# The shared expert of a second batch at the tail of attention, its gate function gathered behind copied products, and gathers spread between scatters

### What does this kernel compute?

```python
x = x + _L0_xattn_ref(_layernorm(x), ctx_1024, ...)        # attention 0 (masked) and 1 (cross), ff 256-1024-256
x = x + _L0_ffn_ref(_layernorm(x), ...)                    # int8 product
x = x + _L1_xattn_ref(_layernorm(x), ctx_1024, ctx_1024, ...)   # attention 2
x = x + _L1_ffn_ref(_layernorm(x), ...)

def _L1_ffn_ref(x, router_w, gate_up_w, down_w, shared_gate_w, shared_up_w, shared_down_w):
    logits = jnp.einsum('btc,ec->bte', x, router_w)
    top_vals, top_idx = jax.lax.top_k(logits, 2)
    gates = jax.nn.sigmoid(top_vals)
    ...                                                    # w_full: the gates at each token's two experts
    gate, up = jnp.split(jnp.einsum('nc,ech->neh', xf, gate_up_w), 2, axis=-1)
    out_all = jnp.einsum('neh,ehc->nec', jax.nn.silu(gate) * up, down_w)
    moe = jnp.einsum('ne,nec->nc', w_full, out_all).reshape(Bb, Tt, C)
    sg = jnp.einsum('btc,sc->bts', x, shared_gate_w)       # shared expert, 512 wide
    su = jnp.einsum('btc,sc->bts', x, shared_up_w)
    shared = jnp.einsum('bts,cs->btc', jax.nn.silu(sg) * su, shared_down_w)
    return moe + shared
```

### Which lines change?

`EARLY_SHARED` goes from 1 to 2. The 16 gate and up products of batches 0 and 1 are placed half a step apart from `END[n] - 7` on; VectorE copies each out of its bank (`keep`), gates into attention weights that are no longer read, ups into `hid`. The gate function is applied in place to a whole batch, from `END[n] + 1.25` on, and multiplied into `hid` in VectorE from `END[n] + 1.5` on. The down products stand between the last attention's own later steps. In `experts` two batches are left, and GpSimd issues 25 gathers ahead and each of the other 22 behind a scatter.

```diff
-EARLY_SHARED = 1
+EARLY_SHARED = 2
@@ batch_order, n == NB - 1; e = END[n] + 4
-                for m, step in enumerate((1.5, 2.5, 3.75, 5.5)):
-                    place(e + step, ("gate", 0, m), ("up", 0, m))
-                for m, step in enumerate((1.75, 2.75, 4, 6)):
-                    place(e + step, ("swish", 0, m))
-                for m, step in enumerate((2.25, 3.25, 4.5, 6)):
-                    place(e + step, ("hid", 0, m))
-                for half in range(2):
-                    place(e + 6.25 + half / 2, ("down", 0, half, 0), ("down", 0, half, 1))
-                    place(e + 6.5 + half / 2, ("sadd", 0, half))
+                jobs = [(what, q, m) for q in range(EARLY_SHARED) for m in range(HT) for what in ("gate", "up")]
+                for i, job in enumerate(jobs):
+                    step = END[n] - 7 + i / 2
+                    place(step, job)
+                    place(step + 0.25, ("keep", *job))
+                for q in range(EARLY_SHARED):
+                    place(END[n] + 1.25 + q / 2, ("swish", q))
+                    place(END[n] + 1.5 + q / 2, ("hid", q))
+                for q, half, step, gap in ((0, 0, 1.5, 1), (0, 1, 2.5, 0.5), (1, 0, 3.75, 0.5), (1, 1, 5.5, 0.5)):
+                    place(e + step, ("down", q, half, 0), ("down", q, half, 1))
+                    place(e + step + gap, ("sadd", q, half))
@@ ScalarE
-                        p, m = at
-                        i = p * HT + m
-                        if i >= 2:
-                            read_done(act, ("up", (i - 2) // HT, (i - 2) % HT))
-                        read(("gate", p, m), (swish[:, i % 2, :],), ACT.Silu)
+                        p = at[0]
+                        read_done(act, ("gate", p, HT - 1))
+                        for g in held_gate[p]:
+                            ins = act.activation(g, g, ACT.Silu)
+                        ins.then_inc(swished, 1)
@@ VectorE
-                def hidden(p, m):
...
-                    left(dve.tensor_tensor(hid[p][:, m, :], bank_of(("up", p, m))[:, :], e, ALU.mult), ("up", p, m))
+                def keep(what, p, m):
+
+                    dst = gate_place(p, m) if what == "gate" else hid[p][:, m, :]
+                    left(dve.tensor_copy(dst, bank_of((what, p, m))[:, :]), (what, p, m))
+
+                def hidden(p):
+
+                    dve.wait_ge(swished, p + 1)
+                    read_done(dve, ("up", p, HT - 1))
+                    for m in range(HT):
+                        ins = dve.tensor_tensor(hid[p][:, m, :], hid[p][:, m, :], gate_place(p, m), ALU.mult)
+                    ins.then_inc(hid_ready, 1)
@@ experts: GpSimd
-                for s in range(TILES):
-                    if s >= ROWS_SEM and s % 2 == 0:
-                        c, i = divmod((s - ROWS_SEM) // 2, QT + HT)
-                        if i < QT:
-                            pool.wait_ge(y_read, c * QT + i + 1)
-                        else:
-                            pool.wait_ge(sg_done, min((c + 1) * HT + i - QT + 2, LATE * HT))
+                for s in range(AHEAD):
+                    i = s - ROWS_SEM
+                    if 0 <= i < QT:
+                        pool.wait_ge(y_read, i + 1)
+                    elif QT <= i < QT + 2 * (HT - 1) and i % 2 == 0:
+                        pool.wait_ge(sg_done, HT + 2 + (i - QT) // 2)
+                    elif 0 <= i - QT - 2 * (HT - 1) < QT:
+                        pool.wait_ge(y_read, QT + 1 + i - QT - 2 * (HT - 1))
                     rows(s)
                 pool.wait_ge(rows_out, 16 * B)
                 for s in range(TILES):
...
+                    if AHEAD + s < TILES:
+                        rows(AHEAD + s)
```

More of the change, by code:

```diff
@@ L319, in jobs_read @@
 def jobs_read(kind, *at):
-    read_by_act = {"hT": "turn", "aT": "attT", "relu": "ff1", "swish": "gate"}
+    read_by_act = {"hT": "turn", "aT": "attT", "relu": "ff1"}
     if kind in read_by_act:
@@ L334, in jobs_read @@
         return "dve", [("down", *at)]
-    if kind == "hid":
-        return "dve", [("up", *at)]
+    if kind == "keep":
+        return "dve", [tuple(at)]
     return "dve", []
@@ L431, in build @@
         hid = [ff_h[:, HT * p:HT * (p + 1), :] for p in range(EARLY_SHARED)]
+        held_gate = [[w_qkv[:, 0:2, :, :, :].rearrange("p a w k n -> p (a w k n)")[:, 0:HT * S]],
+                     [w_qkv[:, 0:2, :, :, :].rearrange("p a w k n -> p (a w k n)")[:, HT * S:],
+                      w_o[:, 0:2, :, :].rearrange("p a k n -> p (a k n)")]]
         w_ff2 = mask0[:, QT:2 * QT, :].rearrange("p a s -> p (a s)").rearrange("p (k n) -> p k n", k=FT)
@@ L522, in build @@
         shared_in = sem("shared_in")
+        swished = sem("swished")
+        hid_ready = sem("hid_ready")
         NORMS = 7
@@ L1092, in _ @@
                 for kind, *at in ORDER:
+                    if kind == "keep":
+                        continue
                     p = at[0] % B
@@ L1139, in _ @@
                     elif kind == "down":
-                        read_done(pe, ("up", p, HT - 1))
+                        pe.wait_ge(hid_ready, p + 1)
                         tokens(("down", *at[0:2]), at[1], hid[p], s_dn, HT, (at[2],))
@@ L1332, in blanks, with gate_place @@
                     dve.memset(bankO[:, :], 0.0).then_inc(consts_dve, 1)
-                def hidden(p, m):
-                    i = p * HT + m
-                    e = swish[:, i % 2, :]
-                    read_done(dve, ("gate", p, m))
-                    left(dve.tensor_tensor(hid[p][:, m, :], bank_of(("up", p, m))[:, :], e, ALU.mult), ("up", p, m))
+                def gate_place(p, m):
+                    pieces = held_gate[p]
+                    per = HT // len(pieces)
+                    return pieces[m // per][:, m % per * S:(m % per + 1) * S]
+                def keep(what, p, m):
[7 more added lines that the diff above has]
+                    ins.then_inc(hid_ready, 1)
                 for kind, *at in ORDER:
+                    if kind == "keep":
+                        keep(*at)
+                        continue
                     p = at[0] % B
@@ L1460, in experts @@
         TURNED_AT = (0, 2)
+        AHEAD = 25
         w_gu = sb("w_gu", [P, NE, KD, 2 * EH], F32)
@@ L1464, in experts @@
         hid = sb("hid2", [P, 2, HT, S], F32)
-        w_now = hid[:, 1, :, :].rearrange("p (i k) n -> p i k n", i=2)
+        w_now = hid[:, LATE % 2, :, :].rearrange("p (i k) n -> p i k n", i=2)
         iota_t = sb("iota_t", [1, TILES], F32)
@@ L1489, in experts @@
         homes = [xr[:, i, :] for i in range(NX)] + [h[:, i, :] for h in spare for i in range(h.shape[1])]
-        homes_free = NX * [0] + 4 * [HT] + 4 * [2 * HT] + 8 * [3 * HT]
+        homes_free = NX * [0] + 4 * [HT] + 4 * [2 * HT] + 8 * [LATE * HT]
         xT = sb("xT", [P, 3, KD, P], F32)
```

### Where does the old version spend its time?

How to read it: one execution, slowest core, us unless ns; L and a number is a source line. 1 busy time by engine, 2 the same in 40 slices (tenths; PEclk the granted TensorE clock), 3 DMA queues, 4 the chain that set the end, 5 groups by cost and what they waited for, 6 DMA issues and landing times. The chain is left out here.

```text
span 1369.0 us, 19214 instructions
## 1 busy us (share of the span) xinstructions
PE 1248.4 (91%) x6164; PEld 611.1 (45%) x6164; DVE 871.5 (64%) x1998; ACT 709.4 (52%) x1290; POOL 521.2 (38%) x731
## 2 busy tenths in 40 slices
PE   7799989989999999999999999998899888999996
PEld 4232332323243324354454453453343334579995
DVE  4889789788878886458557557558868523222221
ACT  2245445556545655546546546546665552126663
POOL 4454151154303411227227127125613032675545
PEclk9799999999999999999999999999999999999998
DMA  8573423324441332132132133122633000994331
GB/s 244 145 250 86 133 77 79 98 73 119 137 131 25 108 94 71 39 108 76 47 95 84 48 87 89 46 84 86 132 93 87 1 16 17 338 270 48 37 34 13
DMA packets 113219, 131.58 MB, mean 96 GB/s; under 512 B 17017, under 2 KB 93305, under 8 KB 112867
## 3 DMA queue, kind: packets, MB, share of 16 engines
q1 hardware_dynamic: 102867, 119.91, 29.9%
q0 software_dynamic: 10256, 10.45, 4.6%
HBM read 83.25 MB, written 48.40 MB: 96 GB/s over the span
## 5 line engine op out<-in xcount | busy, mean ns | idle before, releaser
L1287 DVE TENSOR_REDUCE Mx<-bank 128x1 f32<-128x512 f32 x512 | 338.7, 685 | 203.9 <-PE bank L1021 201.9
L903 ACT ACTIVATE prob<-bank 128x512 f32<-128x512 f32 x576 | 332.1, 594 | 255.8 <-PE bank L1047 254.2
L1047 PE MATMUL bank<-QS,KS 99*128 99x512 bf16 x768 | 295.9, 387 | 38.3 <-ACT prob L903 19.2
L1021 PE MATMUL bank<-KS,QS 96*128 96x512 bf16 x768 | 296.8, 388 | 13.8 <-DVE Mx L1284 8.0
L1060 PE MATMUL bank<-prob,V 128*17 128x512 f32 x1536 | 205.4, 607 | 0.7 <-ACT prob L903 0.7
L903 ACT ACTIVATE prob<-prob 128x512 f32<-128x512 f32 x192 | 120.9, 630 | 159.3 <-DVE prob L1298 158.3
L1047 PEld LDWEIGHTS bank<-QS,KS 99*128 99x128 bf16 x768 | 74.7, 98 | 231.9 <-ACT prob L903 130.2
L1021 PEld LDWEIGHTS bank<-KS,QS 96*128 96x128 bf16 x768 | 76.0, 99 | 123.0 <-issue 47.8
L1284 DVE CUSTOM_DVE_ANT_0 bank<-bank,ff_h 128x512 f32<-128x512 f32 x128 | 87.9, 696 | 21.6 <-PE bank L1021 21.1
L740 POOL TENSOR_SCALAR parts<-rest 128x512 bf16<-128x512 f32 x47 | 29.1, 620 | 185.9 <-DVE rest L1247 185.4
L1594 POOL DMA_INDIRECT out<-yt,home x47 | 73.1, 1555 | 61.7 <-SPq L1551 40.8
(11 more groups left out here) (183 smaller groups left out, 1851.3 us busy)
## 6 DMA issues: line engine op xcount, KB each, us to landing
stack_scr<-parts SPq DMA_DIRECT2D x48, 384.0 KB, 2.6
QS<-stack_scr SPq DMA_DIRECT2D x47, 384.0 KB, 4.1
KS<-stack_scr SPq DMA_DIRECT2D x47, 384.0 KB, 5.1
stack_scr<-parts SPq DMA_DIRECT2D x48, 256.0 KB, 2.9
w_gu<-in_gate_up SPq DMA_DIRECT2D x16, 512.0 KB, 11.3
stack_scr<-parts SPq DMA_DIRECT2D x48, 128.0 KB, 2.9
cT<-in_ctxT SPq DMA_DIRECT2D x8, 512.0 KB, 5.6
w_dn<-in_down SPq DMA_DIRECT2D x16, 256.0 KB, 12.1
```

What stands on the lines that cost most here:

```text
L903: act.activation(prob[:, u % NP_, j, :], src, ACT.Exp, scale=CAST).then_inc(exp_done, 1)
L1021: pe.matmul(m, QS[0:STACK, h, qt * P:(qt + 1) * P], KS[0:STACK, h, :], start=True, stop=True).then_inc(s_full, 1)
L1047: pe.matmul(bankT[e % NT][:, :], KS[0:ROWS, h, kt * P:(kt + 1) * P], QS[0:ROWS, h, :], start=not on_pe, stop=True).then_inc(t_full, 1)
L1287: dve.tensor_reduce(dst, b, AX.X, ALU.max).then_inc(s_read, 1)
```

### How long did it take before?

| what | value |
|---|---|
| median of 3 runs | 1370.98 us (1368.73 to 1374.74) |
| profiled execution, its own time | 1371.05 us |
| its span | 1369.0 us, mean granted clock 0.977 |
| PE, DVE, ACT, POOL busy | 91%, 64%, 52%, 38% |
| value products of the last eight attention steps | start at 1091.18 to 1114.95 us |
| end of the last shared product of batch 0 | 1155.25 us |
| first product of the block `experts` | 1156.62 us |
| first product of the loop over expert tiles | 1221.02 us |
| weights of the experts | 12.6 MB, issued 1165.2 to 1201.8 us, a median of 12.1 us to landing |
| DMA traffic from 1170 to 1220 us | 351 to 370 GB/s |

### What was expected?

It took TensorE and latencies to bound attention's tail, and products and GpSimd's scatters, nearly level, the expert loop. 1371 us plus 9 for the loop's later start plus 7 for the scatter chain gave 1387 us, between 1371 and 1399.

### Did it help?

Run time went up by 2.4%.

| | before | after |
|---|---|---|
| median of 8 runs each | 1371.45 us (1367.93 to 1375.09) | 1404.36 us (1401.21 to 1408.32) |
| ratio, 95% interval | | 1.0238 (1.0218 to 1.0258) |
| profiled execution, own time and span | 1371.05, 1369.0 us | 1407.76, 1405.6 us |
| mean granted clock | 0.977 | 0.960 |

The kernel is 33 us slower. The forecast was 1387 us with 1399 as the upper end. The profiled execution of the changed kernel lies 3 us above its median.

A forecast was written before the change was run, and what follows sets the result against it.

The forecast's parts named there:

- the wait for weights: Second block: the weights, landing near 1214 before, would end last, by some 7 us, holding the expert loop's start.
- The last attention steps: Attention's last eight steps: 27.4 us of added products against 6 to 7 us free, so attention ends some 20 us later.
- The lighter tail: Tail behind attention: old fill mostly stood in gaps of a latency chain; its lighter successor gives back 2 to 3 us.
- The merge: VectorE's last merge in the tail: comes only behind both batches' gate functions and eight multiplies, 5 to 6 us.
- The second block's start: Second block ahead of the expert loop: shared part 21 us shorter, but weights end last by some 7 us.
- The scatter chain: GpSimd's scatters in the expert loop: 22 added gathers, 27 us, about half hidden, lengthen the kernel by 7 us.
- the loop's own slack: Expert loop: slack said to take about half of what the unhidden gathers add to the scatter chain, leaving 7 us.
- The prediction's case for a faster kernel: Tail 10 us shorter without the fill, merge not delayed, gathers hidden: 1361 us; chance of faster by over 0.5% 0.12.

### Why was the prediction wrong?

The prediction said slower, and had the longer steps, the late merge and the wait for weights right, but it said 1387 us with 1399 at most; it was 1404.4. Three terms of its sum failed: what the tail gives back, what the second block gives back, and what gathers between scatters cost.

The main cause: the change moves one batch of shared expert, 20.6 us of TensorE work (1181.50 to 1202.14 in the kernel before), out of a block that isn't paced by TensorE but by GpSimd's gathers and scatters and by the landing of the weights, and puts 27.4 us of products into attention steps where most of it counts. The first block got 24.3 us longer (16.9 in the last attention steps, 5.5 at the merge, 2.0 in the rest of the tail), and the second, which lost that work, got no shorter. From its start to the last scatter it took 204.5 us before and 211.5 after. With the gathers all issued ahead again, as before, it took 204.9 us: the batch taken out was worth nothing there. GpSimd issued its 47 gathers without a pause before (1169.34 to 1227.84) and the first scatter right behind them, and fewer products don't shorten that row; 5.5 us of waits between the gathers and a first gather 1.6 us later even lengthened it, so that by an estimate from these rows the batch could have been worth up to 7 us, not 21. The other 7 us are the interleaved gathers. With the gathers interleaved in both, the batch was worth 5.9 us: 217.4 us with it, 211.5 without. Much of the loss in the first block doesn't come from the second batch at all: with batch 0's products alone moved from the tail into the steps, that block was 10.6 us longer by the same marks, and the kernel took 1381.4 us instead of 1370.1.

Point by point:

- **The last attention steps: right, a little high.** Said 20 us from 27.4 us of products and 6 to 7 us of free time; measured 16.9, so some 10.5 us of the products went into free time. With half of every product left out 10.6 of the 13.7 us came back, so that work did set the length of the steps.
- **The lighter tail gives 2 to 3 us back: wrong, by 4 to 5 us.** In the kernel before, TensorE's last down product ended 1.4 us ahead of the second block; in the changed one TensorE was idle for 9.0 us there, and the block began no earlier behind the turns. It follows GpSimd's last tag dispatch, by 3.1 us before (1153.5 to 1156.60) and by 3.0 us after. The chain through merge, projection, router and dispatch holds the tail, and the fill that was on it, one pair of products of 3.7 us between turn and router, was replaced by a down product of 3.6. The stage took 2.0 us more instead, 1.6 of them in the projection, which ran 5.35 us instead of 3.72 behind 7 us in which TensorE had almost nothing to do. The slow projection isn't the whole reason: with the merge ordered ahead of the gate functions it took 3.72 us again, and the stage was still 1.7 us longer than before. With batch 0's products alone moved out of the tail, this stage took 1.3 us more, not less.
- **The merge, 5 to 6 us: right.** Measured 5.5. With the merge ordered ahead of the gate functions and multiplies the delay was gone (3.3 us instead of 8.8) and the kernel 4.7 us faster.
- **The second block's start, 14 us shorter: wrong, by 5 to 8 us.** That the weights would end last was right: with 13.7 us more of the shared products left out, the loop started no earlier. But the wait was put at 7 us. The prediction's own landing time for the kernel before, near 1214, lies 57 us into the block, and 64.4 us less 21 is 43: by these figures the wait was 14 us, and only half of it stood in the sum. In the changed kernel the last weights landed 53.3 us into the block, TensorE was idle for 10.1 us, the loop started 55.4 us in, against 64.4 before (9 us gained), and its first tiles ran at the low clock, so that the first scatter gained 6.4 us only.
- **The scatter chain, 7 us longer: wrong, by 6.5 us.** The 22 gathers were priced at 27 us, half of it hidden in waits, and then half of the remaining 14 was written off to "the loop's own slack". Both shares were too high. With all gathers ahead in the changed kernel the chain took 126.3 us, with outputs mostly ready; interleaved it took 146.2, so the gathers lengthened it by 19.9 us, and only 7 to 8 of their 27 were hidden. Before, with outputs that were waited for, the chain had taken 132.8 us, 6.4 us more than 126.3, so 13.5 of the 19.9 us counted. The kernel before with the gathers interleaved alone shows the same 146.2 us. What it costs in the end depends on what the shorter row of gathers ahead gives: in the kernel before the first scatter came no earlier and the block was 13.0 us longer, in the changed kernel it came 13.3 us earlier and 6.6 us were lost.

The misses, -3.1 (steps), +4.5 (tail), +7.6 (second block) and +6.5 (scatters), make 15.5 of the 17 us. The prediction's case for a faster kernel, a tail shortened by 10 us by the fill taken out of it, didn't show: with eight of the products moved out of the tail, and nothing else changed but their copies, gate function and multiplies, the kernel took 1381.4 us instead of 1370.1.

Open is what the first 1080 us have to do with it. The profiled execution of the changed kernel was 5.9 us late before the first moved product. Six executions of kernels with moved products were 3.5 us later there in the mean than two without, one of them earlier than both; the range of each kernel's runs (7 us) is as large, and the cause of a difference there, if it is one, is not shown.

### What carries over to other kernels?

Before work is moved out of a stage, ask what ends the stage once it is gone: here it was a transfer of 12.6 MB and the chain of one engine's gathers and scatters, and a table by stage of what each resource alone would need can show that ahead. Filling that stands in the gaps of a latency chain can be free: taken out of this tail it gave nothing back, and put into steps that were nearly full it cost most of its length (16.9 us for 27.4, and 10.6 of the last 13.7). And in-order engines make the place of a batch of side work matter: one batch's gate function and four multiplies ahead of a merge on the critical chain made the turns behind it 3.1 us later, two batches' 5.5 us.

### What did the runs show of the hardware?

- TensorE ran at a lower clock where it had less to do. In the tail of the changed kernel the granted clock was 0.75, against 0.92 before:
```profile
1116.00:1156.60 40.60, 31.89 (x131) 20.08 (x131) 12.51 (x49) 11.17 (x17) 9.50 (x12) 0.92 0.05 14
```
```profile
1138.80:1186.80 48.00, 27.54 (x130) 22.87 (x131) 15.94 (x55) 10.42 (x16) 9.49 (x12) 0.75 0.04 12
```
  These are busy times by engine, then the granted clock, of the tail in the kernel before and in the changed one. In the first 10 us of the expert loop, behind 10.1 us of idle time, it was 0.70, and 16 products took 3.75 us instead of 1.95. The Trainium skill, "TensorE: Matmul & The Clock Gate", section "What's actually happening", states two clocks, 1.2 GHz when idle and 2.4 GHz when busy; the products here agree, with a factor of 1.9. So fill in a latency-bound tail can keep what stands on the chain fast: behind the idle time the projection took 5.35 us instead of 3.72, and with only batch 0's products moved the router's took 3.59 instead of 1.85. What that is worth at the end of the tail is not shown: with the merge ahead of the gate functions the projection took 3.72 us, and the tail was only 0.25 us shorter.
- An indirect DMA keeps GpSimd for 1.55 us (a scatter) or 0.95 us (a gather), but the next scatter that depends on it waits for the landing, 3.7 us after the issue (from 1332.48 on in the changed kernel's chain of waits). The Trainium skill, "Perfetto Trace Analysis", section "DMA Instruction — SWDGE (GPSIMD)", states that the profiled time of such an instruction ends with the generation of its descriptors and not with the movement of the data; the trace agrees.
- The gate function's table took 1.28 us to load (1137.69) and the function began 0.01 us after it; the exponential ahead of it had ended just before the load. The Trainium skill, "ScalarE: Activation LUTs", section "What ACT_TABLE_LOAD costs", gives 1.28 us for the load, which agrees, and about 2.66 us with a drain, which this switch didn't cost.
- A scatter with a gather behind it cost 3.2 us in GpSimd's queue (1252.08 to 1255.33), and the gather hid only where the next scatter had to wait anyway, for a landing or for an output: waits for a landing shrank from 3.0 to about 1.8 us, and waits for outputs of 1.0 to 1.6 us, as the kernel before has them early in the chain, were gone.
